# A recommendation tower's last tile: z transfers on three queues, and another bank for the second last pair's output sums

## What was changed

Tile 1's nine z transfers of the last pair are split by row groups: three on SyncE, three on ScalarE and three on GpSimd. ScalarE's stand behind its last copy into `blocks` and ahead of the y copy of pair 6. The y sums of pair 6 go to t_bank 2 and no longer to x_bank 1; TensorE's wait for the y copy moves from the second dense matmul of tile 0 to the first y sum of pair 7, which uses t_bank 2.

```diff
-POOL_SHIFTS = 4
+POOL_SHIFTS = 3
+ACT_SHIFTS = 3
...
+        def y_sums(s):
+
+            if s == PAIRS - 2:
+                return t_bank[2][0:1, 0:2, :].rearrange("a f p -> a (f p)")
+            return x_bank[1][0:1, 0:PAIR]
...
-            for c in range(SHIFTS - POOL_SHIFTS):
+            for c in range(SHIFTS - POOL_SHIFTS - ACT_SHIFTS):
                 place, source = packed_rows(c, 1, 2)
                 sp.dma_start(place, source).then_inc(z_half_shifted[1], 16)
...
-                act.activation(y_tiles(0, 2), unit_cols(x_bank[1][0:1, 0:PAIR]), ACT.Copy).then_inc(y_copied, 1)
+                act.activation(y_tiles(0, 2), unit_cols(y_sums(s)), ACT.Copy).then_inc(y_copied, 1)
...
                 copy_blocks(s, 1, first)
+                if last:
+                    act.wait_ge(gram_copied[0], 2 * GBANKS * PAIRS)
+                    act.wait_ge(gram_copied[1], 2 * GBANKS * PAIRS)
+                    for c in range(SHIFTS - POOL_SHIFTS - ACT_SHIFTS, SHIFTS - POOL_SHIFTS):
+                        place, source = packed_rows(c, 1, 2)
+                        act.dma_start(place, source).then_inc(z_half_shifted_by_act, 16)
                 if not first:
                     copy_y(s - 1)
...
-                        pe.wait_ge(z_half_shifted[u], 16 * (SHIFTS - u * POOL_SHIFTS))
+                        pe.wait_ge(z_half_shifted[u], 16 * (SHIFTS - u * (POOL_SHIFTS + ACT_SHIFTS)))
                     if u == 1:
                         pe.wait_ge(z_half_shifted_by_pool, 16 * POOL_SHIFTS)
+                        pe.wait_ge(z_half_shifted_by_act, 16 * ACT_SHIFTS)
...
-                pe.matmul(x_bank[1][0:1, 0:PAIR], ones[:, :], products[:, :], start=True, stop=True
+                pe.matmul(y_sums(n), ones[:, :], products[:, :], start=True, stop=True
                           ).then_inc(y_summed, 1)
...
                 layer1_dense(PAIRS - 1 + u, 0, u)
-                if u == 0:
-                    pe.wait_ge(y_copied, PAIRS - 1)
                 layer1_dense(PAIRS - 1 + u, 1, u)
                 layer1(PAIRS - 1 + u, range(M1), u)
                 if u == 1:
+                    pe.wait_ge(y_copied, PAIRS - 1)
                     layer3_of_tile(PAIRS - 1, y_bank[0])
```

More of the change, by code:

```diff
@@ L339, in build @@
         z_half_shifted_by_pool = sem("z_half_shifted_by_pool")
+        z_half_shifted_by_act = sem("z_half_shifted_by_act")
         h1_summed = sem("h1_summed")
```

## The computation

```python
e = jnp.stack([tbl_0[ids[:, 0]], ..., tbl_25[ids[:, 25]]], axis=1)      # 2048 x 26 x 128
combined = jnp.concatenate([dense[:, None, :], e], axis=1)              # 27 vectors
interactions = jnp.einsum('bfd,bgd->bfg', combined, combined)
z = jnp.concatenate([dense, interactions[:, iu, ju]], axis=1)           # iu, ju: above the diagonal
h = jnp.concatenate([z, dense], axis=1)                                 # 2048 x 607
h = jnp.maximum(h @ W_top1 + b_top1, 0.0)                               # 512
h = jnp.maximum(h @ W_top2 + b_top2, 0.0)                               # 256
y = h @ W_top3                                                          # 1
```

## Baseline

| | us |
|---|---|
| kernel before, median of 3 runs | 362.95 (362.59 to 363.09) |
| profiled execution, its own time | 362.56 |
| its span | 360.8 |
| busy: PE | 344.9 (96%) |
| busy: ACT | 178.1 (49%) |
| busy: DVE | 248.1 (69%) |
| busy: POOL | 256.0 (71%) |

### Profiler output for the unedited kernel

How to read it: one execution, slowest core, us unless ns; L and a number is a source line. 1 busy time by engine, 2 the same in 40 slices (tenths; PEclk the granted TensorE clock), 3 DMA queues, 4 the chain that set the end, 5 groups by cost and what they waited for, 6 DMA issues and landing times.

```text
span 360.8 us, 8580 instructions
## 1 busy us (share of the span) xinstructions
PE 344.9 (96%) x3602; PEld 296.0 (82%) x3602; DVE 248.1 (69%) x256; ACT 178.1 (49%) x355; POOL 256.0 (71%) x278
## 2 busy tenths in 40 slices
PE   6967889999999999999999999999999999999997
PEld 5967788778888788777887888888887888898886
DVE  7899879995769674796757937496757949433120
ACT  1997647334543445333463354543463354554553
POOL 5777777777777777777777777777777777777320
PEclk9999999999999999999999999999999999999999
DMA  5992933432125321343113512144113412242210
GB/s 182 365 343 72 279 99 92 134 84 67 53 75 151 81 55 51 96 134 80 55 53 101 138 55 54 56 131 119 55 53 99 114 51 55 59 112 55 64 25 2
DMA packets 22096, 36.03 MB, mean 100 GB/s; under 512 B 6808, under 2 KB 15210, under 8 KB 22058
## 3 DMA queue, kind: packets, MB, share of 16 engines
q0 software_dynamic: 8704, 17.62, 18.0%
q1 hardware_dynamic: 13354, 17.86, 16.2%
HBM read 32.32 MB, written 0.01 MB: 90 GB/s over the span
## 4 chain that ended last, share of the span: by engine, by line
PE 83%; DVE 7%; issue 5%; DMA 3%; ACT 1%; SPq 1%; DVEq 0%
PE x_bank L723 18%; PE x_bank L728 16%; PE g_bank L771 15%; PE x_bank L802 10%; PE t_bank L743 7%; PE x_bank L817 7%; PE x_bank L790 4%; DMA table_raw<-tbl 3%; DVE onehot L518 3%; DVE table_lo L507 2%; DVE blocks L532 1%; PE t_bank L817 1%; PE g_bank L723 1%; PE g_bank L728 1%; PE x_bank L823 1%
## 5 line engine op out<-in xcount | busy, mean ns | idle before, releaser
L479 POOL DMA_INDIRECT rows<-tbl,index x268 | 253.3, 945 | 83.0 <-issue 79.2
L518 DVE TENSOR_TENSOR onehot<-ids,row_number 128x2048 fp32r<-128x2048 int16 (+3 forms) x85 | 179.5, 2170 | 14.3 <-PE x_bank L728 12.7
L723 PE MATMUL x_bank<-onehot,table_hi 128*128 128x512 f32 (+1 forms) x370 | 87.4, 364 | 6.8 <-DVE onehot L518 2.9
L646 ACT ACTIVATE features<-x_bank 128x512 f32<-128x512 f32 (+1 forms) x43 | 40.1, 932 | 87.0 <-PE x_bank L728 82.2
L728 PE MATMUL x_bank<-onehot,table_lo 128*128 128x512 f32 (+1 forms) x370 | 82.6, 351 | 0.0
L532 DVE COPY blocks<-g_bank 26x208 f32<-26x208 f32 x128 | 46.6, 364 | 50.3 <-PE g_bank L771 41.0
L723 PEld LDWEIGHTS x_bank<-onehot,table_hi 128*128 128x128 f32 x370 | 58.4, 189 | 21.9 <-issue 6.4
L728 PEld LDWEIGHTS x_bank<-onehot,table_lo 128*128 128x128 f32 x370 | 61.4, 189 | 9.8
L771 PEld LDWEIGHTS g_bank<-features 128*58 128x58 f32 x2048 | 57.7, 133 | 9.0 <-issue 4.3
L771 PE MATMUL g_bank<-features 128*58 128x52 f32 x2048 | 61.3, 217 | 2.4 <-ACT features L594 1.5
L606 ACT ACTIVATE blocks<-g_bank 26x208 f32<-26x208 f32 x128 | 43.3, 338 | 23.9 <-PE g_bank L771 21.3
(11 more groups left out here) (50 smaller groups left out, 128.5 us busy)
## 6 DMA issues: line engine op xcount, KB each, us to landing
ids<-ids_onehot SPq DMA_DIRECT2D x36, 128.0 KB, 3.2
rows<-tbl,index POOLq DMA_INDIRECT x268, 3.0
table_raw<-tbl SPq DMA_DIRECT2D x6, 512.0 KB, 12.4
table_raw<-tbl SPq DMA_DIRECT2D x4, 640.0 KB, 11.8
dense_feature<-dense_t SPq DMA_DIRECT2D x8, 128.0 KB, 2.8
dense<-dense_t SPq DMA_DIRECT2D x8, 128.0 KB, 2.5
w1z<-w_pairs SPq DMA_DIRECT2D x1, 768.0 KB, 5.0
z<-blocks SPq DMA_DIRECT2D x7, 78.0 KB
```

The costliest lines, as they stand in the source:

```text
L479: pool.indirect_dma_start(out=rows[u][:, n, :], out_offset=None, in_=tables[GATHER_FIELDS[n]], in_offset=bass.IndirectOffsetOnAxis(ap=inde ...
L518: dve.tensor_tensor(onehot[c % ONEHOT_SLOTS][0:KROWS, 0:blocks_made * width].rearrange("p (t c) -> p t c", c=width), ids[0:KROWS, col:end_ ...
L646: act.activation(slots[:, at:at + SHIFT * len(pairs) - SHIFT + 1:SHIFT, :], lookup_sums(s, i).rearrange("d (h c) -> d h c", c=PAIR), ACT.C ...
L723: pe.matmul(sums, table_hi[k][0:KROWS, kt, :], onehot_block(c, kt), start=kt == 0, stop=False)
```

## Expected

TensorE was taken to bound the last 15 us without slack; the 0.4 us gain is lost in the relu wait, which moves everything behind it by 1.2 us: 362.95 + 1.2 = 364.1 us, rounded down a little, range 362.5 to 365.0.

## On the chip

New time over old: 1.0095, so slower.

The changed kernel takes 366.43 us (364.85 to 366.78, 6 runs) and the kernel before 362.88 us (362.28 to 363.09, 6 runs, those quoted ahead among them): ratio 1.0095, 95% interval 1.0076 to 1.0114, 3.5 us slower. The profiled execution took 366.49 us, its span is 364.7 us, and the mean granted clock 0.995.

What follows compares the result with a forecast made beforehand.

Steps and rivals of the forecast that it cites:

- What bounds the tail: In the last 15 us, TensorE sets the time with no slack; delaying one of its matmuls delays the end.
- the length of the issues: ScalarE's three z issues ahead of the first relu: SyncE's 807 ns each, lasting from 346.06 to about 348.5 us.
- the clock was left out: Behind the wait for the first relu: all later TensorE work moves by 1.2 us, with no clock term.
- The gain ahead of the wait: Second dense matmul, first half of pair 7: starts at about 346.0, not 346.43 us; 0.4 us gained, then lost waiting.
- z's arrival: Last tile's z lands earlier, but its matmuls follow the dense ones without a gap, so nothing comes off the chain.

## Looking back

### Why the direction was right and the size was wrong

The forecast was a loss of 1.2 us (364.1 us, at most 365.0); the loss is 3.5 us.

- **What bounds the tail.** The forecast had TensorE as the chain there, with ScalarE's relu releasing the third quarter of layer one (layer one is worked in four quarters, and the third needs a bank that this relu empties). That is what happened: TensorE's only wait in the tail that the change added is for this relu.
- **The main cause.** ScalarE issues three transfers ahead of its y copy and its first relu, and is held by them for 3.45 us. TensorE then waits 2.54 us for the relu, and starts the third quarter 2.2 us later than before. With the split put back to SyncE and GpSimd, and the y sums left in their new bank, the kernel takes 362.2 us, 0.3 us less than the one before (362.52 beside it); with one transfer on ScalarE in place of three it takes 363.27 us (362.7 beside it).
- **First step that failed: the length of the issues.** The forecast took SyncE's 0.81 us for each, 2.4 us in all. The second and third take 0.85 and 0.83 us, near enough (that they have fewer rows did not make them shorter, as the forecast had it), but the first takes 1.71 us. That moves the relu by another microsecond. Having used ScalarE's queue at the start of the kernel does not shorten it (1.706 us); in a run without issues of SyncE, where ScalarE had the three largest transfers, it is 1.457 us. Why it is long stays open.
- **Second step that failed: the clock was left out.** The forecast let everything behind the wait move by its length alone. But after 2.5 us of idle time TensorE's granted clock was 0.50 from about 351.8, and layer two of the first tile took 3.17 us in place of 2.00. From the third quarter to the end it is 1.63 us more than before in the profile, 1.58 of it by the clock. It is shown by two things: with ten useless matmuls in the wait the clock stays at 1.0 and the kernel takes 364.65 us and not 366.43; and the one of the changed kernel's six runs that kept its clock at 1.0 took 364.85 us. The Trainium skill, "TensorE: Matmul & The Clock Gate", section "What's actually happening", says that the point at which the clock rises at a kernel's start differs between runs of the same kernel. The six runs here show the like for a fall in mid-kernel: five had a mean clock of 0.995 and one 1.0.
- **The gain ahead of the wait.** Taking the y sums out of the bank that the second dense matmul needs was put at 0.4 us, to be lost in the wait. With the bank changed alone the stretch from the y sum to the end is 0.48 us shorter and the time 0.3 us less (ratio 0.999, 0.9981 to 0.9999), so the gain is as forecast, and that it is lost in the wait holds too: in the changed kernel the third quarter starts right behind the relu, which runs right behind the issues and the y copy. What the forecast did not say is that the new bank is needed more with the split than without it: with the split alone, and the y sums in their old bank, TensorE waits 3.86 us for the y copy behind ScalarE's issues, and the kernel takes 367.99 us, 1.6 us more than with both.
- **z's arrival.** The forecast held that landing sooner buys nothing. It holds: with only the bank changed (five issues on SyncE, four on GpSimd, and TensorE half a microsecond early), the last z data is moved by about 350.8, and tile 1's matmuls on it start at 351.24 right behind their dense ones. The Trainium skill, "DMA: Bandwidth & Descriptors", section "Issuing engines are not separate DMA queues", says that issuing from several engines saves only the issuing engine's time. The traces agree: SyncE was spared two issues of 0.8 us, for which nobody waited.

The sum in the profiles: 1.2 us forecast, 1.0 us more for the length of the issues, 1.6 us for the clock, 3.8 us in all. By the medians it is 3.5 us; the profiled execution of the kernel before took 362.56 us, 0.3 us less than its median of 362.88.

### What to carry to other kernels

A queue of an engine that also computes is not free: ahead of moving an issue there, count the issues (0.85 us each here, 1.7 us the first) against the room that this engine has until someone waits for it; here the room was about 1.0 us (TensorE was done with the quarters ahead at 347.86, ScalarE free at 346.17, and its copy and first relu take 0.67) and the engine was held for 3.45. Where a change makes TensorE wait in a stretch in which it did not, ask also what the clock does afterwards. A part of a change that helps by itself (the other bank, 0.3 us) is worth timing apart from the one that it came with, and so is the other alone: here the split alone costs 5.5 us, the bank alone gives 0.3, and both together cost 3.5, so the parts do not add up.

### What the runs showed of the hardware that was not expected

- ScalarE's first z issue in the tail takes 1.71 us, the next ones 0.85 us, in every trace with SyncE issuing beside it; in the one without SyncE, and with larger transfers, 1.46 and 0.81 us. The longest of SyncE's for tile 1 takes 0.88 us, its first. A small load issued by ScalarE at the start took 0.41 us.
- In none of these traces does ScalarE compute while it issues: in that of the changed kernel its next activation starts 0.11 us behind the end of the third. The Trainium skill, "Perfetto Trace Analysis", section "DMA Instruction — HWDGE (DVE, Sync)", has the sequencer free for its next instruction only at the end of the profiled span; this agrees.
- With an idle time of TensorE of 0.8 us (in the trace) the clock stayed at 1.0 in all 10 runs. With one of 2.5 us the lower clock followed in 5 of the 6 runs of the changed kernel and not in the sixth, and in 3 of the 4 runs of the kernel in which ScalarE also issued a small load (b2) at the start; with one of 2.21 us (three issues on ScalarE, six on GpSimd) it followed in the only run. With one of 3.86 us (the split alone) the clock was at 0.50 when work resumed, and the mean clock was below 1.0 in all 4 runs.
- The clock falls at no fixed point of the wait: 1.4 us after work had resumed in the trace of the changed kernel (about 351.8, work from 350.40), 0.9 us after in that with b2 issued by ScalarE (about 350.9, work from 350.03), and within the idle time in that of the split alone (about 348.1, work from 349.94). So a wait can end at full clock and still be paid for behind its end.
